# A linear recurrence stepped four tokens at a time instead of two, with its maps folded per chunk ahead of the transposition

### What is the reference?

```python
r = heads(proj(x_r, W_r))
w = -jax.nn.softplus(heads(proj(x_w, W_w)))
k = jnp.tanh(heads(proj(x_k, W_k)))
v = heads(proj(x_v, W_v))
a = _l2norm(heads(proj(x_a, W_a)))
b = _l2norm(heads(proj(x_b, W_b)))
...
def step(S, ins):
    r_t, w_t, k_t, v_t, a_t, b_t = ins
    Sa = jnp.einsum('bhvk,bhk->bhv', S, a_t)
    S = S * jnp.exp(w_t)[:, :, None, :] + Sa[..., None] * b_t[:, :, None, :] + v_t[..., None] * k_t[:, :, None, :]
    o = jnp.einsum('bhvk,bhk->bhv', S, r_t)
    return (S, o)
```

### What does the change do?

A step of the recurrence now takes four tokens (Q = 4). The maps of the four tokens are composed for a whole chunk in the layout of the projections, before the rows are stored to DRAM: in three rounds (j = 2, 3, 4) GpSimd forms products, TensorE sums them over a head's 8 channels with a block matrix, VectorE applies the sums and ScalarE keeps those that the outputs need. The folded maps and the kept sums go through DRAM with the other rows. GpSimd's pair preparation and VectorE's reduction of dots per block are gone, and so is GpSimd's last addition to the outputs. The orders of the engines are rewritten around it; layer 0's routing of the chunk after next stands between the rounds, and four experts of the next chunk instead of three lie ahead of a chunk's first step.

```diff
-HB, PB = 16, 8
+HB, Q = 16, 4
+QB = HB // Q
...
+            def leave(n):
                 sp.dma_start(scr_seq[n].rearrange("b r t -> r b t")[:, :, span], tiles(dense[:, n, :])).then_inc(r.scr, 16)
+            sp.wait_ge(r.kept, per(c, 5, V_ + 1))
+            leave(V_)
+            sp.wait_ge(r.wp, per(c, 3, 3))
+            leave(R_)
+            sp.dma_start(scr_aw[c].rearrange("b r x -> r b x"), aw.rearrange("p (b g) x -> p b (g x)", b=B)).then_inc(r.scr, 16)
+            sp.wait_ge(r.upd, per(c, 3, 3))
+            leave(K_)
+            leave(B_)
+            sp.wait_ge(r.cd, per(c, 3, 3))
+            sp.dma_start(scr_cd[c].rearrange("b h x -> h b x"),
+                         cds[0:P:DH, :, :].rearrange("p (b g) x -> p b (g x)", b=B)).then_inc(r.scr, 16)
             sp.wait_ge(r.scr, per(c, 96, 96))
             if c >= 2:
-                sp.wait_ge(r.oadd, (c - 1) * NB)
-            for k, n in enumerate((R_, W_, K_, V_, A_, B_)):
-                src = scr_seq[n].rearrange("b (h k) t -> (b h) k t", h=H)
-                for half in range(2):
-                    rows = src[:, 4 * half:4 * half + 4, span] if n == V_ else src[:, :, span]
-                    to = seq_v[:, c % 2, :, :] if n == V_ else seqs[:, c % 2, PLACE[n], :, :]
-                    sp.dma_start(to[64 * half:64 * half + 64], rows).then_inc(r.seq, 16)
+                sp.wait_ge(r.osum, (c - 1) * NB)
+            for half in range(2):
+                to = slice(64 * half, 64 * half + 64)
+                for n in (V_, K_, B_, R_):
+                    rows = scr_seq[n].rearrange("b (h k) t -> (b h) k t", h=H)
+                    if n == V_:
+                        sp.dma_start(seq_v[c % 2][to], rows[:, 4 * half:4 * half + 4, span]).then_inc(r.seq, 16)
+                    else:
+                        sp.dma_start(seqs[c % 2][to, PLACE[n], :, :], rows[:, :, span]).then_inc(r.seq, 16)
+                sp.dma_start(seq_aw[c % 2][to], scr_aw[c].rearrange("b (h k) x -> (b h) k x", h=H)).then_inc(r.seq, 16)
+                sp.dma_start(seq_cd[c % 2][to].rearrange("p g x -> p (g x)"), scr_cd[c].rearrange("b h x -> (b h) x")).then_inc(r.seq, 16)
...
+        YS = slice(K_, B_ + 1, B_ - K_)
+        flat = xi[:, :, :].rearrange("p n t -> p (n t)")
+        aw = sq[:, :, :].rearrange("p n t -> p (n t)")[:, 0:T // Q * (Q + 1)].rearrange("p (g x) -> p g x", x=Q + 1)
+        def ys(j):
+            return dense[:, YS, :].rearrange("p y (g q) -> p g y q", q=Q)[:, :, :, 0:j]
+        def token(n, j):
+            return dense[:, n, :].rearrange("p (g q) -> p g q", q=Q)[:, :, j - 1]
+        def over_ys(col, j):
+            return col.unsqueeze(2).unsqueeze(3).to_broadcast([P, T // Q, 2, j])
+        def products_of(first, j):
+            return flat[:, first:first + 2 * j * T // Q].rearrange("p (g y s) -> p g y s", y=2, s=j)
+        def halves(j, banks):
+            w = T // Q // len(banks)
+            return [(slice(w * n, w * n + w), to[:, 0:2 * j * w]) for n, to in enumerate(banks)]
+        DOTS = {2: [ring[1]], 3: [ring[0]], 4: [ring[2], ring[0]]}
+        RDOTS = {2: [ring[2]], 3: [ring[1]], 4: [ring[1], ring[2]]}
+        def pool_fold(pool, c, j):
+            if j == 2:
+                pool.wait_ge(r.kept, per(c, 5, 4))
+                pool.wait_ge(r.unit, per(c, 2, 2))
+            else:
+                pool.wait_ge(r.upd, per(c, 3, j - 2))
+                pool.wait_ge(r.rdot, per(c, 3, j - 2))
+            pool.tensor_tensor(products_of(0, j - 1), ys(j - 1), over_ys(token(A_, j), j - 1), ALU.mult).then_inc(r.pr, 1)
+            pool.tensor_tensor(products_of(768, j - 1), ys(j - 1), over_ys(token(R_, j - 1), j - 1), ALU.mult).then_inc(r.rp, 1)
+            pool.tensor_tensor(ys(j - 1), ys(j - 1), over_ys(token(W_, j), j - 1), ALU.mult).then_inc(r.yw, 1)
+            pool.wait_ge(r.yw, per(c, 3, j - 1))
+            if j == 2:
+                pool.tensor_copy(aw[:, :, 0], token(A_, 1))
+            else:
+                pool.wait_ge(r.wp, per(c, 3, j - 2))
+            pool.tensor_tensor(aw[:, :, j - 1], token(A_, j), token(W_, j - 1), ALU.mult)
+            pool.tensor_tensor(token(R_, j - 1), token(R_, j - 1), token(W_, j - 1), ALU.mult)
+            pool.tensor_tensor(aw[:, :, Q] if j == Q else token(W_, j), token(W_, j), token(W_, j - 1), ALU.mult).then_inc(r.wp, 1)
+        def pe_fold(pe, c, j):
+            pe.wait_ge(r.pr, per(c, 3, j - 1))
+            if j == 4:
+                pe.wait_ge(r.cd, per(c, 3, 1))
+                pe.wait_ge(r.tmp, per(c, 3, 2))
+            for rows, to in halves(j - 1, DOTS[j]):
+                m = pe.matmul(to, blk_mean[:, :], products_of(0, j - 1)[:, rows].rearrange("p g y s -> p (g y s)"), start=True, stop=True)
+            m.then_inc(r.dot, 1)
+            pe.wait_ge(r.rp, per(c, 3, j - 1))
+            if j == 3:
+                pe.wait_ge(r.tmp, per(c, 3, 1))
+            elif j == 4:
+                pe.wait_ge(r.cd, per(c, 3, 2))
+                pe.wait_ge(r.tmp, per(c, 3, 3))
+            for rows, to in halves(j - 1, RDOTS[j]):
+                m = pe.matmul(to, blk_mean[:, :], products_of(768, j - 1)[:, rows].rearrange("p g y s -> p (g y s)"), start=True, stop=True)
+            m.then_inc(r.rdot, 1)
+        def dve_fold(dve, c, j):
+            dve.wait_ge(r.dot, per(c, 3, j - 1))
+            for rows, by in halves(j - 1, DOTS[j]):
+                part = products_of(0, j - 1)[:, rows].rearrange("p g y s -> p g (y s)")
+                col = token(B_, j)[:, rows]
+                m = dve.scalar_tensor_tensor(out=part, in0=by.rearrange("p (g x) -> p g x", x=2 * j - 2), scalar=float(DH),
+                                             in1=col.unsqueeze(2).to_broadcast([P, col.shape[1], 2 * j - 2]), op0=ALU.mult, op1=ALU.mult)
+            m.then_inc(r.tmp, 1)
+            dve.wait_ge(r.tmp, per(c, 3, j - 1))
+            dve.wait_ge(r.yw, per(c, 3, j - 1))
+            dve.tensor_tensor(ys(j - 1), ys(j - 1), products_of(0, j - 1), ALU.add).then_inc(r.upd, 1)
+        def act_fold(act, c, j):
+            if c == 0:
+                act.wait_ge(r.init, 4)
+            act.wait_ge(r.rdot, per(c, 3, j - 1))
+            for rows, by in halves(j - 1, RDOTS[j]):
+                to = cds[:, rows, 6 * (j - 2):6 * (j - 1)].rearrange("p g (y s) -> p g y s", y=2)[:, :, :, 0:j - 1]
+                m = act.activation(to, by.rearrange("p (g y s) -> p g y s", y=2, s=j - 1), ACT.Copy, scale=float(DH))
+            m.then_inc(r.cd, 1)
...
+        def pool_inputs(pool, blk):
+            wide = [P, HB, I, DH]
+            if blk:
+                pool.wait_ge(r.vk, blk)
+            pool.tensor_tensor(vk[:, :, :, :, :].rearrange("p q j i k -> p (q j) i k"), v_of(blk).rearrange("p i t -> p t i").unsqueeze(3).to_broadcast(wide),
+                               seq_of(blk, K_).rearrange("p k t -> p t k").unsqueeze(2).to_broadcast(wide), ALU.mult).then_inc(r.vkp, 1)
+            pool.wait_ge(r.vkp, 2 * blk + 1)
+            pool.tensor_tensor(vk[:, :, 0:2, :, :], vk[:, :, 0:2, :, :], vk[:, :, 2:4, :, :], ALU.add).then_inc(r.vkp, 1)
+            pool.wait_ge(r.vkp, 2 * blk + 2)
+            pool.tensor_tensor(terms[:, buf, :, 2 * Q + 1, :, :], vk[:, :, 0, :, :], vk[:, :, 1, :, :], ALU.add).then_inc(r.vk, 1)
         def dve_steps(dve, c, t0, t1):
-            for n in range((c * P + t0) // 2, (c * P + t1) // 2):
-                blk, s = n // PB, n % PB
+            for n in range((c * P + t0) // Q, (c * P + t1) // Q):
+                blk, q = n // QB, n % QB
                 buf = blk % 2
-                if s == 0:
+                if q == 0:
                     dve.wait_ge(r.vk, blk + 1)
                     if blk >= 2:
-                        dve.wait_ge(r.oadd, blk - 1)
+                        dve.wait_ge(r.oprod, blk - 1)
                 if n:
                     dve.wait_ge(r.step, n)
-                    prev = hist[:, ((n - 1) // PB) % 2, (n - 1) % PB, :, :]
+                    prev = hist[:, ((n - 1) // QB) % 2, (n - 1) % QB, :, :]
                 else:
                     prev = state0[:, :, :]
-                dve.tensor_tensor(terms[:, buf, s, 0:3, :, :], prev.unsqueeze(1).to_broadcast([P, 3, I, DH]),
-                                  by_state[:, buf, :, :, s].unsqueeze(2).to_broadcast([P, 3, I, DH]), ALU.mult).then_inc(r.prod, 1)
+                g = n % (P // Q)
+                by = seq_aw[c % 2][:, :, (Q + 1) * g:(Q + 1) * g + Q + 1].rearrange("p k j -> p j k")
+                wide = [P, Q + 1, I, DH]
+                dve.tensor_tensor(terms[:, buf, q, 0:Q + 1, :, :], prev.unsqueeze(1).to_broadcast(wide),
+                                  by.unsqueeze(2).to_broadcast(wide), ALU.mult).then_inc(r.prod, 1)
                 dve.wait_ge(r.prod, n + 1)
-                dve.tensor_reduce(sums[:, buf, s, :, :], terms[:, buf, s, 0:2, :, :], AX.X, ALU.add).then_inc(r.sum, 1)
```

(254 more changed lines are left out.)

80 lines of the change are left out of this document (11 added, 69 removed).

### What does the profiler show before the change?

One profiled execution on the slowest core, in us unless ns is written; L12 is line 12 of the kernel. 1 busy time (PEld: TensorE's weight loads), 2 busy tenths in 40 slices (PEclk: granted clock), 3 DMA queues, 4 the chain that ended last, 5 costly groups with the idle time before them and its releaser, 6 DMA issues.

```text
span 1531.1 us, 24680 instructions
## 1 busy us (share of the span) xinstructions
PE 1239.1 (81%) x8668; PEld 701.8 (46%) x8668; DVE 1037.7 (68%) x2987; ACT 642.8 (42%) x1314; POOL 462.8 (30%) x857
## 2 busy tenths in 40 slices
PE   4999999999999999798933694398627787777977
PEld 2344444444444443475622473256316565644521
DVE  5566666666664661214299789979998888956666
ACT  0255565565664656234202330132113444634555
POOL 2132322000000000000266456546563534422334
PEclk8699999999997999699977795689565756675876
DMA  3000000000000001122601520431250200010111
GB/s 102 15 3 17 17 19 2 17 2 18 2 17 2 2 1 57 45 69 69 145 14 42 117 83 0 99 80 36 64 95 6 68 1 8 1 70 7 63 63 70
DMA packets 64859, 61.49 MB, mean 40 GB/s; under 512 B 6449, under 2 KB 51537, under 8 KB 63553
## 3 DMA queue, kind: packets, MB, share of 16 engines
q1 hardware_dynamic: 56424, 44.83, 11.5%
q10 hardware_dynamic: 8312, 15.09, 3.3%
HBM read 45.62 MB, written 8.45 MB: 35 GB/s over the span
## 4 chain that ended last, share of the span: by engine, by line
DVE 29%; PE 19%; issue 4%; ACT 2%; SPq 2%; POOL 2%; DMA 1%; ACTq 0%; POOLq 0%; DVEq 0%
DVE terms L1075 6%; DVE terms L1080 5%; DVE hist L1083 4%; DVE sums L1078 3%; PE st_bank L786 3%; PE st_bank L776 2%; PE pv_bank L776 2%; DVE x_sb L845 1%; SPq L992 1%; PE st_bank L1379 1%; DVE dots L1037 1%; DVE o_seq L1120 1%; DVE mx L1460 1%; PE st_bank L1727 1%; DVE p L1455 1%
## 5 line engine op out<-in xcount | busy, mean ns | idle before, releaser
L644 ACT ACTIVATE probs<-st_bank 128x512 f32<-128x512 f32 (+3 forms) x576 | 271.7, 524 | 213.8 <-PE st_bank L471 212.5
L471 PE MATMUL st_bank<-q_t,k_t 32*128 32x512 f32 (+4 forms) x1152 | 311.3, 577 | 0.3 <-ACT probs L644 0.2
L451 PE MATMUL smax_bank<-k_t,q_t 32*128 32x512 f32 (+3 forms) x490 | 181.1, 573 | 6.6 <-DMA k_t<-qk_f 5.8
L495 PE MATMUL pv_bank<-probs,v_aug 128*32 128x256 f32 (+5 forms) x2048 | 158.6, 383 | 2.4 <-ACT heads_T L656 1.8
L471 PEld LDWEIGHTS st_bank<-q_t,k_t 32*128 32x128 f32 (+1 forms) x1152 | 105.5, 181 | 99.5 <-ACT probs L644 50.9
L451 PE MATMUL mix_bank<-k_t,q_t 32*128 32x512 f32 (+3 forms) x270 | 142.1, 607 | 0.0
L451 PE MATMUL st_bank<-k_t,q_t 32*128 32x512 f32 (+3 forms) x264 | 136.7, 599 | 0.1
L786 PEld LDWEIGHTS st_bank<-down,hidden 128*128 128x128 f32 x1024 | 120.8, 195 | 19.3 <-issue 11.9
L669 POOL TENSOR_SCALAR sdev<-meanvar 128x4 f32<-128x4 f32 x24 | 5.7, 237 | 404.8 <-DVE meanvar L546 404.8
L786 PE MATMUL st_bank<-down,hidden 128*128 128x128 f32 x1024 | 121.2, 278 | 5.2 <-DVE x_sb L845 5.2
L1075 DVE TENSOR_TENSOR terms<-hist,by_state 128x96 f32<-128x96 f32 x255 | 110.8, 435 | 6.0
(11 more groups left out here) (377 smaller groups left out, 2654.6 us busy)
## 6 DMA issues: line engine op xcount, KB each, us to landing
seqs<-scr_seq SPq DMA_DIRECT2D x40, 256.0 KB, 7.1
w_all<-scr_w SPq DMA_DIRECT2D x8, 1024.0 KB, 5.6
up<-in_up ACTq DMA_DIRECT2D x28, 256.0 KB, 2.9
down<-in_down ACTq DMA_DIRECT2D x28, 256.0 KB, 3.2
scr_seq<-dense SPq DMA_DIRECT2D x24, 256.0 KB, 2.4
q_t<-qk_f SPq DMA_DIRECT2D x32, 64.0 KB, 2.1
k_t<-qk_f SPq DMA_DIRECT2D x16, 73.6 KB, 2.2
x_sb<-in_x SPq DMA_DIRECT2D x4, 256.0 KB, 2.6
```

The lines of the kernel that those rows point to most:

```text
L451: m = pe.matmul(to[:, 0:w], q_t[at, g, qt * P:(qt + 1) * P], k_t[at, g, 0:w], start=True, stop=True)
L471: pe.matmul(score_banks[u % 3][0:kn, 0:T - q0], k_t[at, g, k0:k0 + kn], q_t[at, g, q0:T], start=True, stop=True).then_inc(a.st, 1)
L495: m = pe.matmul(pv_bank[32 * j:32 * j + 32, q0 + at:q0 + at + w], v_aug[0:kn, kt, 4 * g + j, :], probs[0:kn, (2 * v + j // 2) % NPR, j % 2 ...
L644: act.activation(probs[0:kn, q % NPR, k, 0:T - q0], score_banks[u % 3][0:kn, 0:T - q0], ACT.Exp).then_inc(a.ex, 1)
```

### How fast was the old version?

| | before |
|---|---|
| median of 3 executions | 1527.88 us (1527.18 to 1529.12) |
| profiled execution, its time / its span | 1532.92 / 1531.1 us |
| PE busy, share | 1239.1 us, 81% |
| DVE busy, share | 1037.7 us, 68% |
| ACT busy, share | 642.8 us, 42% |
| POOL busy, share | 462.8 us, 30% |
| chain that ended last, largest shares | DVE 29%, PE 19% |

### What did the forecast say?

Layer 1's recurrence was taken as bound mostly by each step's four serial VectorE operations, with TensorE's experts taking over near chunk ends: 1528 - 114 + 20 - 6 + 18 + 17 = 1463 us, between 1425 and 1497.

### What happened to the run time?

The kernel now needs 0.89% less time.

The kernel became faster by about 0.9%: a median of 1515.2 us against 1528.7 us beside it, a ratio of 0.9911 (95% interval 0.9891 to 0.9932). The profiled execution has a span of 1515.8 us against 1531.1 us before.

A forecast was written before the change was run, and what follows sets the result against it.

The forecast's parts named there:

- 20, 18 and 17 us: Fold's costs: VectorE operations in four chunks; exposed fold in the first chunk; later chunks' GpSimd waits and outlasting experts.
- The step's saving: Layer 1's recurrence on VectorE: four tokens from 2.74 to 1.85 us, 0.89 us less for 128 steps, minus 114 us.
- how the rows were scaled: VectorE's four step rows scaled from widths 96, 64, 64, 128 to 160, 128, 128, 192, estimating 1.85 us.
- The fold's own time on VectorE: Two added VectorE operations of 256, 512 and 768 columns per chunk: 5.1 us, four times, plus 20 us.
- The dots' reduction against the wider output reduction: On VectorE, losing the dots' reduction against a wider output reduction: about minus 6 us.
- The fold ahead of the first step: First chunk, between projections and store, unhidden: GpSimd some 21 us, less pair preparation, plus 18 us.
- in later chunks it hides behind steps: Later chunks: fold hidden, but VectorE may wait for GpSimd and four experts outlast steps; plus 17 us in all.
- The strongest way to be slower: Fold's rounds stop GpSimd, TensorE, VectorE about 30 us per chunk, experts keep remaining gain: about 1545 us; slower 0.07.
- neighbours hold part of the gain: Later chunks: four experts on TensorE outlast the eight or nine steps beside them; within the plus 17 us.

### Why was the prediction wrong?

The direction was right, the size was not: 1463 us was forecast (1425 to 1497) and 1515.2 us measured, 13.5 us gained instead of 65.

The main cause of the measured outcome is the new fold. With the fold left out and all else as changed, the kernel took 1417.8 us, a ratio of 0.9262 against 0.9911: the fold costs 99 us of the 113 us that the rest of the change wins. The prediction had 55 us for it (20, 18 and 17 us, the experts in the last of them), so 44 of the 52 us by which the sum was off lie here; the other 7 or so are gains, 120 us forecast and 113 measured.

Point by point:

- The step's saving was forecast as 114 us on VectorE, from 1.85 us for four tokens. The four operations take 1859 ns, and their groups fell from 349.5 to 237.4 us, by 112 us. Right, though how the rows were scaled is not said: straight lines through the two products (340 ns for 64 columns, 435 for 96) and the two reductions (220 for 64, 373 for 128) would have given 2.05 us and 87 us. Without the fold the kernel gained 113 us in all, but not evenly: counted from the first mixing (VectorE's first mixing of layer 1's rows, the work just ahead that the change leaves as it was, at which the traces differ by up to 13 us) 42, 34 and 30 us in the first three chunks and 4 in the last, where the steps give VectorE 28 us each.
- The fold's own time on VectorE was put at 20 us; it took 19.5. The dots' reduction against the wider output reduction was put at minus 6 us. The reductions went from 19.3 + 21.6 to 34.4 us, minus 6.5 us. Right.
- The fold ahead of the first step was put at 18 us, "with nothing to hide it". Counted from the first mixing, the first step is done 26.1 us later than before (20.9 us by the traces as they stand). The mechanism was right and the size near: with a quarter of the fold's 20 us on VectorE, 23 us had been set aside. What was counted were GpSimd's operations, which are busy for 17.9 us there; the three rounds took 27.3 us from the first product to the last of the sums kept for the outputs.
- The step that failed is "in later chunks it hides behind steps", with 17 us for all of VectorE's waits there and the experts. Between the kernel after and the one without the fold the lag grows by 20.8, 17.5 and 28.7 us over the first three chunks, 67 us in all; 32 us had been set aside for it (the 17, and three quarters of the fold's 20 us of VectorE time). The fold does not hide: its three rounds pass through GpSimd, TensorE, VectorE and ScalarE, each of which does its instructions in order, so whatever stands behind a round in any of the four orders waits with it.
- What waits is not only VectorE's steps. In the first chunk ScalarE stood 8 us for the third round and with it the exponential of layer 0's routing, which needs nothing from the fold and had its input 16 us before it ran; the routing then held VectorE 4.6 us and the experts behind it. In the third chunk the first queries of cross attention stand behind the chunk's stores and loads in one DMA queue: the chunk's v was stored 16.4 us earlier than before, counted from the first mixing, its last row waited for the fold, and the queries were issued 2.0 us later. With the fold of the last chunk alone left out they were issued 31.8 us earlier than after, and the kernel took 1481.8 us, a ratio of 0.9706: 31 us less.
- The price was read from the wrong quantity: GpSimd's element work where nothing hides the fold, VectorE's waits elsewhere. From the first product to the last kept sum the rounds took 27.3, 30.6, 26.0 and 29.0 us in the four chunks, against 26.1, 20.8, 17.5 and 28.7 us of lag. With GpSimd's operations cut to an eighth, order and waits kept, the kernel still took 1493.5 us (ratio 0.9729), and with those of all four engines cut to an eighth 1472.7 us (0.9623): about 44 of the 99 us go with the work, and 55 us are rounds, waits and the work that is left (GpSimd's operations are still busy for 25 of 77 us). Ahead of the first step nearly all of it stays (22.0 of 26.1 us), where TensorE has an expert between the rounds; in the three chunks after it less than half (30.5 of 67.0 us).
- The strongest way to be slower, engines stopped "for about 30 us in every chunk", was the mechanism that came about, at 18 to 29 us in each of four places. Its other half did not: the experts did not keep "the rest of the gain", of which 113 us are there without the fold, and so the kernel still ended faster.
- That neighbours hold part of the gain was right. The prediction named the experts: at the first chunk's end TensorE is busy for 19.00 of 19.00 us, and steps thinned by a further 5 us of VectorE time leave that stretch at 18.3 us (tokens 100 to 128) instead of 18.8. It did not name cross attention, which stands between the last chunk's steps: that chunk takes 143 us against 150 us before, though its 32 steps cost VectorE 28 us less. With the fold in place, steps thinned by 93 us of VectorE time in all bought only 32 us (1482.4 us, ratio 0.9699).

What stays open: how the 55 us divide, within a chunk, between the waits on each engine. No run moved the routing or the experts out from between the rounds, or the queries ahead of the chunk's loads, so that another order would be faster is not shown.

### What carries over to other kernels?

Work that is moved out of a loop into a chain over several in-order engines has to be priced by the time from its first input to its last output, waits behind foreign work included, and by everything that stands behind it in each engine's order and DMA queue: here each chain lasted 26 to 31 us and cost 18 to 29, and cutting its work to an eighth gave back less than half of the price. A gain on the busiest engine reaches the end only where that engine is what the next release waits for: compare when the same item of work is done in the two traces, and every place that gives the gain back shows as a step in the difference. Count both traces from a piece of work just ahead that the change leaves alone: here their starts differed by up to 13 us. To place such a chain, an order in which independent work, here the routing and the next stage's first loads, does not queue behind its rounds would be the thing to try; no run here did.

### What did the runs show of the hardware that was not expected?

VectorE's operations with two inputs in SBUF (the engines' working memory) slow far more beside GpSimd's wide fold operations than the means had suggested. From VectorE's timeline of the kernel after, while GpSimd ran the fold's third round (853.9 to 861.1 us) and after it:

```profile
853.98 1.89 DVE L1147 TENSOR_TENSOR terms<-sums,seqs 128x128 f32<-128x128 f32 x1
855.90 0.49 DVE L1151 TENSOR_REDUCE hist<-terms 128x32 f32<-128x192 f32 x1
...
872.08 0.38 DVE L1147 TENSOR_TENSOR terms<-sums,seqs 128x128 f32<-128x128 f32 x1
872.49 0.48 DVE L1151 TENSOR_REDUCE hist<-terms 128x32 f32<-128x192 f32 x1
```

The same product of 128 columns took 1.89 us and 0.38 us; over the trace its mean is 1.18 us for the 11 that overlap a fold operation and 0.38 us for the 61 that overlap nothing on GpSimd. The reductions, with one input, keep 0.49 us. The Trainium skill, "SBUF — State Buffer", section "Who interferes with whom", says that VectorE with two SBUF inputs and GpSimd's reads exclude each other for a whole instruction and that reductions do not contend; the trace agrees: the 1.89 us product began beside a GpSimd operation of 1.73 us (853.91 to 855.64 us) and ended 0.2 us after it, and the reductions were not slowed. It is a small part of the loss: the mean over all 128 of these products is 525 ns with the fold and 490 ns without.

TensorE's granted clock was also lower behind the fold's first gap. In the run with all widths cut, the expert right after the first round took 6.49 us and the one after the second 3.79 us for the same 32 matmuls; in the run with no fold the first took 4.28 us. The granted clock in these stretches (two of the run with all widths cut, then the first expert of the run with no fold):

```profile
723.10:729.50 6.40, 6.40 (x34) 6.40 (x35) 0.27 (x1) 0.21 (x1) 1.89 (x9) 0.56 0.01 3
734.60:738.30 3.70, 3.70 (x35) 3.70 (x35) 0.45 (x2) 0.55 (x2) 1.68 (x6) 1.00 0.10 27
```

```profile
720.70:725.00 4.30, 4.30 (x34) 4.30 (x34) 0.69 (x1) 0.00 (x0) 0.00 (x0) 0.87 0.54 155
```

0.56 is mostly the lower of the two levels (1.2 GHz), after waits of TensorE of 2.1 us for the norms and 1.3 us for the fold's first products; 0.87 is the upper (2.4 GHz) for most of the stretch, after the wait for the norms alone; 1.00 is the upper throughout.
